# Inverse roots from ScalarE's square root, a residual add shared by VectorE and GpSimd, stores by batch, and picked rows laid side by side in DRAM

## The chip, the cores and the metric

The kernel runs on one core of a Trainium2 chip. The metric is the device time of one execution in microseconds; a lower one is better.

## What is computed

The reference is one transformer layer on x of 16 batches, 512 tokens and 128 features, in float32. Both halves have the form "x plus the layer norm of a function of the layer norm of x":

```python
x = x + _layernorm(attn(_layernorm(x)))      # 16 heads of 8, causal, low-rank q, k, v of rank 32
x = x + _layernorm(ffn(_layernorm(x)))       # a shared GEGLU expert, and 12 routed ones of which each token takes 2

def _layernorm(x, axis=-1, eps=1e-05):
    m = jnp.mean(x, axis=axis, keepdims=True)
    v = jnp.var(x, axis=axis, keepdims=True)
    return (x - m) / jnp.sqrt(v + eps)
```

So there are four layer norms. Each needs, for every token, the inverse root of a variance. The change touches the first (on the input) and the fourth (on the output of the feed-forward half).

## The kernel before, in words

A tile is 128 tokens on the 128 partitions, with the features along the free dimension. A batch has NT = 4 tiles, a pair of batches has R = 8, and the whole input, 64 tiles, stays in SBUF as x_sb. Each engine has its own instruction list, written out by hand in program order, and semaphores hold the lists together; nothing is reordered at run time. The kernel runs in five stages.

**First layer norm and projections.** x arrives in four groups of 2, 2, 4 and 8 batches (X_LOADS, line 295). For each group VectorE takes statistics (line 1349), joins them to mean and variance (line 1359), and adds epsilon (line 1370). GpSimd raises the result to the power -0.5 (inverse_root, lines 130 to 132, called at 640), and VectorE multiplies by minus the mean (line 1372, shift1). After that ScalarE and VectorE normalise the rows of a batch (lines 806 and 1379), TensorE turns them (line 1000), ScalarE copies the turned rows (line 781), TensorE projects v (line 1015), and ScalarE copies v (line 786). ScalarE's list has two copies of the projection weights (lines 775 and 776) ahead of its first normalisation, and runs through the batches in the order of lines 810 to 826; batch 8 is the first that needs the fourth group. TensorE's list starts the attention loop (line 1087 is its first product) only when the batches up to 7 are done.

**Attention**, 64 steps of four heads; **shared expert and routing**, by batch; and **routed experts**, 76 tiles of 256 tokens, bound by TensorE's products of lines 1296, 1297 and 1308. The change does not touch their instructions. In the routing stage each token's row gets a tag, which says where the row that an expert makes of it will lie in ys_dram (iota at line 597, written into the rows at line 924). In the expert stage GpSimd stores 128 rows at a time at these places with an indirect DMA (line 746). ScalarE's table of functions is loaded before the first copy, and later before each change between Gelu and Exp.

**The last stage** (lines 559 to 579, 751 to 765, 968 to 977, 1322 to 1332, 1708 to 1733) works by pairs of batches, n from 0 to 7:

- SP picks the pair's rows from ys_dram, two DMAs of 512 KB (line 565), into one of three buffers; pick n+3 is issued when TensorE has summed pair n (line 573).
- GpSimd adds the two picked rows of each token, in two halves of 4 tiles (line 757).
- TensorE sums the shared expert's output and the picked sum in PSUM, by an identity matrix (lines 1329 and 1331), half by half.
- VectorE takes statistics of the sums (line 1714), joins them (1718), adds epsilon (1721); GpSimd makes the inverse root (line 765, which is line 132 in the profile); VectorE makes the shift in two small steps (1730 and 1733).
- ScalarE normalises the 8 tiles (line 975) into one of two buffers of final.
- VectorE adds x (line 1725), and SP stores both batches of the pair with one DMA of 512 KB (line 577).

The order of each list matters here. GpSimd's is: picked add of pair 0, then for each n the picked add of n+1 and the power of n. VectorE's is, for each n from 0 to 9: statistics, moments and epsilon of pair n; the add of x for pair n-2; the shift of pair n-1.

## Time and profile before

| | |
|---|---|
| three runs, us | 1233.49 median (1232.48 to 1238.64) |
| the profiled execution's own time, us | 1235.84 |
| its span, first to last instruction, us | 1234.1 |
| mean granted TensorE clock | 0.955 |
| TensorE busy | 1064.0 us, 86% of the span |
| VectorE busy | 845.6 us, 69% |
| ScalarE busy | 753.4 us, 61% |
| GpSimd busy | 656.6 us, 53% |
| DMA | 110.45 MB, 90 GB/s in the mean |

The profile is of one execution; its span is 1.7 us shorter than that execution's time, and that time is 2.4 us above the median of the runs. PE is TensorE's matrix products, PEld its weight loads, DVE is VectorE, ACT ScalarE, POOL GpSimd, SP the queue that issues most DMAs. L1714 is line 1714 of the kernel. In a timeline or chain the first number is the start in us from the span's start and the second the duration; in brackets stands how long the engine had been idle, and what ended that. The granted clock is a share of the full speed.

### The profile page before, as it was taken

What the parts mean: (1) busy time and instruction counts of PE and PEld (TensorE: products, weight loads), DVE (VectorE), ACT (ScalarE), POOL (GpSimd) and SP (SyncE); (2) the same over time, 40 slices, a digit from 0 to 9 for tenths busy, and PEclk for the clock granted to TensorE, in tenths of its full rate; (3) what the DMA queues carried; (4) which work ended last, traced back from release to release, by engine and by line L of the source; (5) the groups of instructions that cost most, each with busy time, mean ns of one, the idle gap of its engine ahead of it and who ended that gap; (6) DMA issues with size and microseconds to landing.
All of it is one profiled execution on the core that took longest, in us unless ns stands there. A gap on an engine that the chain in (4) does not pass through costs nothing.

```text
span 1234.1 us, 31898 instructions
## 1 busy us (share of the span) xinstructions
PE 1064.0 (86%) x8452; PEld 615.4 (50%) x8452; DVE 845.6 (69%) x2394; ACT 753.4 (61%) x1311; POOL 656.6 (53%) x1201
## 2 busy tenths in 40 slices
PE   4689999999999999988878998749999999999763
PEld 2543333333333333322356665328888888888621
DVE  6677778787778777777288887315666666666456
ACT  4677777677777676766536566316666666666425
POOL 3146666666666666664305777742444444444465
PEclk9799999999999999999868999879999999999988
DMA  8213333333333333333251111132222222222184
GB/s 222 75 55 105 98 88 99 91 92 102 98 92 95 89 92 103 96 108 106 72 180 36 55 54 56 53 95 55 63 66 61 61 61 62 63 65 64 40 259 150
DMA packets 138685, 110.45 MB, mean 90 GB/s; under 512 B 32395, under 2 KB 130754, under 8 KB 138434
## 3 DMA queue, kind: packets, MB, share of 16 engines
q1 hardware_dynamic: 127394, 89.28, 26.0%
q0 software_dynamic: 8960, 18.63, 4.2%
q10 hardware_dynamic: 2272, 1.86, 0.5%
q8 instruction: 25, 0.41, 0.1%
q14 instruction: 34, 0.28, 0.1%
HBM read 57.65 MB, written 52.89 MB: 90 GB/s over the span
## 4 chain that ended last, share of the span: by engine, by line
PE 62%; DVE 11%; issue 10%; POOL 9%; ACT 4%; DMA 3%; SPq 1%; ACTq 1%; DVEq 0%; POOLq 0%
PE ps L1151 11%; PE ps L1296 8%; PE ps L1297 8%; PE ps L1308 8%; POOL xs_dram L736 6%; DVE maxima L1430 5%; PE ps L1079 5%; PE ps L1110 5%; PE ps L1070 2%; PE ps L1087 2%; PE ps L1133 2%; PE ps L1284 1%; ACT outT_area L865 1%; PE ps L1316 1%; POOL pT_area L132 1%
## 5 line engine op out<-in xcount | busy, mean ns | idle before, releaser
L1430 DVE TENSOR_REDUCE maxima<-ps 128x8 f32<-128x1024 f32 x320 | 386.9, 1222 | 118.6 <-PE ps L1079 108.6
L858 ACT ACTIVATE pT_area<-ps 128x1024 f32<-128x1024 f32 x320 | 327.3, 1025 | 144.1 <-PE ps L1110 143.5
L746 POOL DMA_INDIRECT ys_dram<-quad_area,place_cur x152 | 145.5, 957 | 204.4 <-issue 159.8
L644 POOL TENSOR_SCALAR_AFFINE_SELECT pT_area<-pT_area 128x256 f32<-128x256 f32 (+1 forms) x448 | 190.4, 439 | 110.1 <-ACT pT_area L858 109.2
L1151 PE MATMUL ps<-pT_area,quad_area 128*32 128x512 f32 (+3 forms) x2048 | 191.3, 447 | 0.0
L736 POOL DMA_INDIRECT xs_dram<-quad_area,idx_cur x128 | 122.9, 960 | 89.2 <-issue 88.0
L1110 PE MATMUL ps<-quad_area 64*128 64x512 bf16 (+3 forms) x1024 | 124.8, 302 | 25.3 <-DVE maxima L1430 21.5
L1296 PE MATMUL ps<-quad_area 128*128 128x256 f32 x456 | 137.0, 382 | 1.3 <-ACT quad_area L944 1.3
L1297 PE MATMUL ps<-quad_area 128*128 128x256 f32 x456 | 136.4, 381 | 0.0
L1686 DVE SCALAR_TENSOR_TENSOR quad_area<-ps,be_cur,xnT 128x256 f32<-128x256 f32 x228 | 103.2, 481 | 48.1 <-ACT xnT L952 45.5
L952 ACT ACTIVATE xnT<-ps,be_cur 128x256 f32<-128x256 f32 x228 | 98.6, 465 | 49.7 <-PE ps L1297 49.6
L1079 PE MATMUL ps<-quad_area 61*128 61x128 bf16 (+2 forms) x1792 | 127.2, 245 | 0.0
L1308 PE MATMUL ps<-quad_area,outT_area 128*128 128x256 f32 x456 | 111.1, 380 | 0.4 <-DVE outT_area L1690 0.4
L1079 PEld LDWEIGHTS ps<-quad_area 61*128 61x128 bf16 x1792 | 51.3, 95 | 105.0 <-issue 99.5
L1297 PEld LDWEIGHTS ps<-quad_area 128*128 128x128 f32 x456 | 87.2, 191 | 12.0
L1296 PEld LDWEIGHTS ps<-quad_area 128*128 128x128 f32 x456 | 81.4, 192 | 10.0 <-issue 1.9
L1308 PEld LDWEIGHTS ps<-quad_area,outT_area 128*128 128x128 f32 x456 | 80.8, 190 | 8.5 <-DVE outT_area L1690 0.6
L940 ACT ACTIVATE quad_area<-pT_area 128x768 f32 x76 | 64.1, 844 | 25.4 <-issue 25.4
L1110 PEld LDWEIGHTS ps<-quad_area 64*128 64x128 bf16 x1024 | 39.7, 95 | 77.6 <-DVE maxima L1430 61.5
L1087 PE MATMUL ps<-mask_q,ident_bf 64*64 64x512 bf16 x256 | 53.2, 404 | 21.1 <-DVE maxima L1430 6.4
L1151 PEld LDWEIGHTS ps<-pT_area,quad_area 128*32 128x32 f32 x2048 | 40.7, 108 | 58.8 <-issue 54.7
L961 ACT ACTIVATE quad_area<-ps,be_cur 128x256 f32<-128x256 f32 x76 | 36.0, 474 | 53.6 <-PE ps L1308 53.6
(210 smaller groups left out, 1607.4 us busy)
## 6 DMA issues: line engine op xcount, KB each, us to landing
qk_dram<-split_area SPq DMA_DIRECT2D x192, 128.0 KB, 2.3
quad_area<-qk_dram SPq DMA_DIRECT2D x256, 96.0 KB, 2.3
row_area<-xs_dram SPq DMA_DIRECT2D x76, 132.0 KB, 2.2
pT_area<-ys_dram SPq DMA_DIRECT2D x16, 512.0 KB, 4.9
pT_area<-in_L_ffn_We SPq DMA_DIRECT2D x12, 384.0 KB, 7.2
out_dram<-pT_area SPq DMA_DIRECT2D x8, 512.0 KB, 2.9
xs_dram<-row_area SPq DMA_DIRECT2D x6, 528.0 KB, 4.2
ys_dram<-quad_area,place_cur POOLq DMA_INDIRECT x152, 2.2
```

The source lines that it names most:

```text
L644: return pool.affine_select(out=blocks, in_=blocks, compare_op=ALU.is_ge, fill=0.0, base=0, pattern=[[0, count], [1, P]], channel_multipli ...
L736: pool.indirect_dma_start(xs_dram, at, rows_cur[:, b % DEPTH, t, :], None).then_inc(s_scat[par], 16)
L746: pool.indirect_dma_start(ys_dram, at, ys[:, ns % 2, h, :], None).then_inc(s_yst[ns % 2], 16)
L858: act.activation(pT[:, gs % 2, n, :], ps[:, bank:bank + 2, :].rearrange("p a b -> p (a b)"), ACT.Exp).then_inc(s_exp, 1)
L1079: return pe.matmul(ps[:, bank + rg, at:at + keys], rows(2 * rg + head, 0, qt * P, qt * P + P, slot, ROWS - 3), rows(2 * rg + head, 1, firs ...
L1110: last = pe.matmul(ps[:, bank + rg, at:at + w], rows(2 * rg + head, 1, kb * P, kb * P + P, slot, ROWS), rows(2 * rg + head, 0, kb * P, T, ...
L1151: last = pe.matmul(ps[32 * i:32 * i + 32, bank, kb * P:T], v_cur[:, slot, kb, i, :], pT[:, buf, n, 512 * rg + at:512 * rg + at + w], start ...
L1296: pe.matmul(ps[:, ring, 0:RT], w1_cur[:, par, HR + k * P:HR + (k + 1) * P], xsT[:, par, :], start=True, stop=True)
L1297: pe.matmul(ps[:, ring, RT:2 * RT], w1_cur[:, par, k * P:(k + 1) * P], xsT[:, par, :], start=True, stop=True).then_inc(s_he, 1)
L1308: last = pe.matmul(ps[:, YT_BANK, 0:RT], w2_cur[:, par, k * P:(k + 1) * P], hidT[:, par, k, :], start=(k == 0), stop=(k == CHUNKS - 1))
L1430: dve.tensor_reduce(to, ps[:, bank:bank + 2, :].rearrange("p a (j k) -> p a j k", k=P), AX, ALU.max).then_inc(s_mxf, 1)
L1686: dve.scalar_tensor_tensor(out=hidT[:, par, k, :], in0=ps[:, ring, RT:2 * RT], scalar=be_cur[:, ns % 8, k:k + 1], in1=gelE[:, ring, :], op ...
```

## The change

Four things are changed.

- The power on GpSimd goes, and with it the constant minus_half. For the first layer norm ScalarE takes a square root, and VectorE its reciprocal, then one Newton step of three instructions on that, and the shift. For the last one ScalarE takes the root and VectorE the reciprocal, without a Newton step. ScalarE's square root of group k stands at a fixed place in its list: group 0 behind the weight copies, group 1 behind the copy of batch 0, group 2 ahead of batch 4, group 3 ahead of batch 8. In the last stage the root of pair n+1 stands ahead of the normalisation of pair n.
- The add of x is halved: VectorE adds it for the first batch of a pair, GpSimd for the second, when ScalarE has normalised that half. GpSimd's list becomes, for each n from 0 to 9: picked add of pair n; add of x for the second batch of pair n-2.
- Each batch is stored by a DMA of its own (256 KB), the first one when VectorE has added x, the second when GpSimd has.
- The tags change so that in ys_dram the 16 rows that one partition picks for a pair lie side by side; a pick then reads 4 KB per partition and DMA in one run, where it read 4 runs of 1 KB.

```diff
-ROOT1_OPS = 2
+ROOT1_OPS = 6
-def inverse_root(pool, y, v, exponent):
-    return pool.tensor_tensor(y, v, exponent[:, 0:v.shape[-1]], ALU.pow)
...
@@ SP, last stage
             def pick(n):
+                of_pair = ys_dram[2 * R * P * n:2 * R * P * (n + 1)].rearrange("(p a r) c -> p a (r c)", p=P, a=2)
                 for h in range(2):
-                    at = 2 * (R * n + NT * h) * P
-                    sp.dma_start(picked[:, n % 3, NT * h:NT * h + NT].rearrange("p t k c -> p t (k c)"),
-                                 ys_dram[at:at + 2 * NT * P].rearrange("(t p k) c -> p t (k c)", p=P, k=2)).then_inc(s_pick[n % 3], 16)
+                    sp.dma_start(picked[:, n % 3, NT * h:NT * h + NT].rearrange("p t k c -> p (t k c)"),
+                                 of_pair[:, h]).then_inc(s_pick[n % 3], 16)
...
                 if n >= 2:
-                    sp.wait_ge(s_fin, n - 1)
-                    sp.dma_start(out[2 * n - 4:2 * n - 2].rearrange("b (t p) c -> p (b t) c", p=P), final[:, n % 2]).then_inc(s_out[n % 2], 16)
+                    for h in range(2):
+                        sp.wait_ge(s_fin[h], n - 1)
+                        sp.dma_start(out[2 * n - 4 + h].rearrange("(t p) c -> p t c", p=P),
+                                     final[:, n % 2, NT * h:NT * h + NT]).then_inc(s_out[n % 2], 16)
@@ GpSimd
-            pool.iota(tag_i[:, BLANKS:BLANKS + 2 * TILES], pattern=[[1, 2], [2 * P, TILES]], base=0, channel_multiplier=2)
+            pool.iota(tag_i[:, BLANKS:BLANKS + 2 * TILES], pattern=[[1, 2], [2 * R * P, B // 2], [2, R]], base=0, channel_multiplier=2 * R)
-            pool.memset(minus_half[:], -0.5)
-            for k, (first, last_b) in enumerate(X_LOADS):
-                tiles = slice(NT * first, NT * last_b)
-                pool.wait_ge(s_root1, ROOT1_OPS * k + 1)
-                inverse_root(pool, rstd1[:, tiles], root1[:, 0, tiles], minus_half).then_inc(s_pow1, 1)
...
-            add_picked(0)
-            for n in range(PAIRS):
-                ring = n % 3
-                if n + 1 < PAIRS:
-                    add_picked(n + 1)
-                pool.wait_ge(s_seedC, SEED_OPS * (n + 1))
-                inverse_root(pool, rstd3[:, ring, :], root3[:, ring, 0, :], minus_half).then_inc(s_newtC, 1)
+            for n in range(PAIRS + 2):
+                if n < PAIRS:
+                    add_picked(n)
+                if n >= 2:
+                    second = final[:, n % 2, NT:R]
+                    pool.wait_ge(s_normal, 2 * n - 2)
+                    pool.tensor_tensor(second, second, pair_of(x_sb, n - 2)[:, NT:R], ALU.add).then_inc(s_fin[1], 1)
@@ ScalarE
+            def root(k):
+                tiles = slice(NT * X_LOADS[k][0], NT * X_LOADS[k][1])
+                act.wait_ge(s_root1, ROOT1_OPS * k + 1)
+                act.activation(root1[:, 1, tiles], root1[:, 0, tiles], ACT.Sqrt).then_inc(s_sqrt1, 1)
+
+            root(0)
             normal_rows(0)
             normal_rows(1)
             keep_xT(0)
+            root(1)
             first_parts(0)
...
             keep_v(1)
+            root(2)
             for b in range(3, LATE):
+                if b + 1 == LATE:
+                    root(3)
                 normal_rows(b + 1)
...
+            def final_root(n):
+                act.wait_ge(s_seedC, SEED_OPS * (n + 1))
+                act.activation(root3[:, n % 3, 1], root3[:, n % 3, 0], ACT.Sqrt).then_inc(s_newtC, 1)
+
+            final_root(0)
             for n in range(PAIRS):
                 par = n % 2
-                act.wait_ge(s_shift, 2 * n + 2)
+                if n + 1 < PAIRS:
+                    final_root(n + 1)
+                act.wait_ge(s_shift, 3 * n + 3)
                 if n >= 2:
-                    act.wait_ge(s_out[par], 16 * (n // 2))
+                    act.wait_ge(s_out[par], 32 * (n // 2))
...
@@ VectorE, first layer norm
+            def inverse(k):
+                tiles = slice(NT * X_LOADS[k][0], NT * X_LOADS[k][1])
+                dve.wait_ge(s_sqrt1, k + 1)
+                y, v, t = rstd1[:, tiles], root1[:, 0, tiles], root1[:, 2, tiles]
+                then(dve.reciprocal(y, root1[:, 1, tiles]))
+                dve.wait_ge(s_root1, roots)
+                then(dve.tensor_tensor(t, y, y, ALU.mult))
+                dve.wait_ge(s_root1, roots)
+                then(dve.scalar_tensor_tensor(out=t, in0=t, scalar=-0.5, in1=v, op0=ALU.mult, op1=ALU.mult))
+                dve.wait_ge(s_root1, roots)
+                then(dve.scalar_tensor_tensor(out=y, in0=t, scalar=1.5, in1=y, op0=ALU.add, op1=ALU.mult))
+                dve.wait_ge(s_root1, roots)
+                then(dve.scalar_tensor_tensor(out=shift1[:, tiles], in0=mv1[:, tiles, 0], scalar=-1.0, in1=rstd1[:, tiles],
+                                              op0=ALU.mult, op1=ALU.mult))
...
@@ VectorE, last stage
                 if n >= 2:
-                    dve.wait_ge(s_normal, n - 1)
-                    dve.tensor_tensor(final[:, n % 2], final[:, n % 2], pair_of(x_sb, n - 2), ALU.add).then_inc(s_fin, 1)
+                    first = final[:, n % 2, 0:NT]
+                    dve.wait_ge(s_normal, 2 * n - 3)
+                    dve.tensor_tensor(first, first, pair_of(x_sb, n - 2)[:, 0:NT], ALU.add).then_inc(s_fin[0], 1)
                 if 1 <= n <= PAIRS:
                     ring = (n - 1) % 3
                     dve.wait_ge(s_newtC, n)
+                    dve.reciprocal(rstd3[:, ring], root3[:, ring, 1]).then_inc(s_shift, 1)
+                    dve.wait_ge(s_shift, 3 * n - 2)
```

In VectorE's list of the first layer norm, inverse(k) stands right behind the moments of group k. ScalarE counts s_normal after each half of a pair, and the waits on it are doubled to match.

## Rows read from the trace of the kernel before

**Rows 1.** The page, chain that ended last, its shares by engine.

```profile
PE 62%; DVE 11%; issue 10%; POOL 9%; ACT 4%; DMA 3%; SPq 1%; ACTq 1%; DVEq 0%; POOLq 0%
```

**Rows 2.** The chain in order of time, first stretch: start, duration, what.

```profile
28.63 2.91 POOL pT_area L132
...
31.56 0.17 DVE pT_area L1372
...
40.48 5.43 POOL pT_area L132
```

**Rows 3.** ScalarE's timeline, where batch 8 is normalised.

```profile
46.17 0.88 ACT L806 ACTIVATE row_area<-x_sb,pT_area 128x128 f32<-128x128 f32 x2 [4.23 <-DVE pT_area L1372]
```

**Rows 4.** The chain in order of time, last stretch.

```profile
1172.98 4.76 DMA pT_area<-ys_dram
...
1179.13 2.08 PE ps L1331 x2
1181.21 1.71 PE ps L1329 x2
1182.91 1.66 PE ps L1331 x2
...
1193.09 1.69 DVE st L1714 x8
...
1194.80 0.65 DVE pT_area L1718 x8
...
1195.48 0.18 DVE pT_area L1721
...
1195.73 2.55 POOL pT_area L132
1198.28 1.24 POOL pT_area L757
...
1199.57 1.12 PE ps L1331 x2
1200.69 0.86 PE ps L1329 x2
1201.55 0.87 PE ps L1331 x2
...
1204.84 1.05 DVE pT_area L1721
...
1229.41 1.22 DVE pT_area L1725
```

**Rows 5.** ScalarE's groups by line: table loads, and an 8-column instruction (busy, mean ns).

```profile
L887 ACT ACT_TABLE_LOAD x7 | 9.0, 1283 | 0.1
...
L887 ACT ACTIVATE v_all<-v_all 128x8 f32<-128x8 f32 x8 | 1.7, 208 | 0.1
...
L772 ACT ACT_TABLE_LOAD x1 | 1.3, 1283 | 1.8 <-issue 1.8
```

**Rows 6.** Windows: us, busy PE, PEld, DVE, ACT, POOL; granted clock, DMA share, GB/s.

```profile
48.30:54.40 6.10, 6.04 (x41) 4.58 (x42) 2.69 (x4) 2.43 (x6) 0.00 (x0) 0.50 0.03 0
549.60:553.00 3.40, 3.31 (x36) 1.50 (x38) 1.23 (x1) 1.51 (x2) 0.76 (x3) 0.51 0.73 204
628.20:650.00 21.80, 19.67 (x87) 16.75 (x88) 19.19 (x123) 9.02 (x21) 0.00 (x0) 0.50 0.17 56
```

**Rows 7.** Timeline of the last stretch, first statistics of pair 1 and first normalisation.

```profile
1188.03 1.68 DVE L1714 BATCH_NORM_STATS2 st<-ps 128x6 f32<-128x128 f32 x8 [0.87 <-PE ps L1331]
...
1191.74 2.90 ACT L975 ACTIVATE pT_area<-ps,pT_area 128x128 f32<-128x128 f32 x8 [26.76 <-DVE pT_area L1733]
```

**Rows 8.** TensorE's timeline, two products after a long wait.

```profile
549.69 0.60 PE L1087 MATMUL ps<-mask_q,ident_bf 64*64 64x512 bf16 x1 [2.84 <-DMA quad_area<-qk_dram]
...
628.27 1.12 PE L1208 MATMUL ps<-ident,quad_area 128*128 128x128 f32 x4 [4.67 <-ACT quad_area L914]
```

**Rows 9.** DMA issues of the last stretch: count, KB each, median us to landing.

```profile
out_dram<-pT_area SPq DMA_DIRECT2D x8, 512.0 KB, 2.9
```

More of the change, by code:

```diff
@@ L298, in build @@
         s_latT = sem("latT_done"); s_latT_sb = sem("latT_copied"); s_wmul = sem("w_multiplied"); s_wsb = sem("w_ready")
-        s_stats = sem("ln_stats"); s_aggr = sem("ln_moments"); s_root1 = sem("ln_root_steps"); s_pow1 = sem("ln_roots_ready"); s_xn = [sem(f"xn_half{n}_ready") for n in range(2)]
+        s_stats = sem("ln_stats"); s_aggr = sem("ln_moments"); s_root1 = sem("ln_root_steps"); s_sqrt1 = sem("ln_roots_ready"); s_xn = [sem(f"xn_half{n}_ready") for n in range(2)]
         s_xT = sem("xT_done"); s_xT_sb = sem("xnT_ready"); s_vp = sem("v_projected"); s_vsb = sem("v_ready")
@@ L330, in build @@
         s_wt = sem("weight_steps"); s_added = sem("picked_added"); s_sum = sem("routed_sums"); s_shift = sem("shift_ready"); s_normal = sem("normalised"); s_pick = [sem(f"rows_picked{n}") for n in range(3)]
-        s_st3 = sem("stats3"); s_seedC = sem("seedC"); s_newtC = sem("newtonC"); s_fin = sem("final_steps")
+        s_st3 = sem("stats3"); s_seedC = sem("seedC"); s_newtC = sem("newtonC"); s_fin = [sem(f"final_half{n}_ready") for n in range(2)]
         s_out = [sem(f"out_stored{n}") for n in range(2)]
@@ L966, in _ @@
             expert_steps(act, expert_tile)
+            def final_root(n):
+                act.wait_ge(s_seedC, SEED_OPS * (n + 1))
+                act.activation(root3[:, n % 3, 1], root3[:, n % 3, 0], ACT.Sqrt).then_inc(s_newtC, 1)
+            final_root(0)
             for n in range(PAIRS):
                 par = n % 2
-                act.wait_ge(s_shift, 2 * n + 2)
+                if n + 1 < PAIRS:
+                    final_root(n + 1)
+                act.wait_ge(s_shift, 3 * n + 3)
                 if n >= 2:
-                    act.wait_ge(s_out[par], 16 * (n // 2))
-                for t in range(R):
-                    last = act.activation(final[:, par, t, :], summed(n, t), ACT.Identity,
-                                          scale=rstd3[:, n % 3, t:t + 1], bias=shift[:, n % 3, t:t + 1])
-                last.then_inc(s_normal, 1)
+                    act.wait_ge(s_out[par], 32 * (n // 2))
+                for h in range(2):
+                    for t in range(NT * h, NT * h + NT):
+                        last = act.activation(final[:, par, t, :], summed(n, t), ACT.Identity,
+                                              scale=rstd3[:, n % 3, t:t + 1], bias=shift[:, n % 3, t:t + 1])
+                    last.then_inc(s_normal, 1)
         @block.tensor
@@ L1322, in _ @@
             for n in range(PAIRS):
-                ge(pe, s_normal, n - 3)
+                ge(pe, s_normal, 2 * (n - 3))
                 for h in range(2):
@@ L1351, in statistics, with then @@
                 stats += 1
+            def then(ins):
+                nonlocal roots
+                roots += 1
+                ins.then_inc(s_root1, 1)
             def moments(k):
-                nonlocal roots
                 tiles = range(NT * X_LOADS[k][0], NT * X_LOADS[k][1])
@@ L1362, in moments @@
                 tiles = slice(tiles.start, tiles.stop)
-                y, v = rstd1[:, tiles], root1[:, 0, tiles]
-                def then(ins):
-                    nonlocal roots
-                    roots += 1
-                    ins.then_inc(s_root1, 1)
-                then(dve.tensor_scalar(v, mv1[:, tiles, 1], EPS, None, ALU.add))
-                dve.wait_ge(s_pow1, k + 1)
-                then(dve.scalar_tensor_tensor(out=shift1[:, tiles], in0=mv1[:, tiles, 0], scalar=-1.0, in1=y, op0=ALU.mult, op1=ALU.mult))
+                then(dve.tensor_scalar(root1[:, 0, tiles], mv1[:, tiles, 1], EPS, None, ALU.add))
+            def inverse(k):
[12 more added lines that the diff above has]
+                                              op0=ALU.mult, op1=ALU.mult))
             def normal_rows(b):
@@ L1396, in _ @@
             moments(0)
+            inverse(0)
             normal_rows(0)
@@ L1400, in _ @@
             moments(1)
+            inverse(1)
             first_rests(0)
@@ L1409, in _ @@
             moments(2)
+            inverse(2)
             statistics(3, LATE, B)
             moments(3)
+            inverse(3)
             dve.wait_ge(s_w2, 160)
```

7 lines of the change are left out of this document (3 added, 4 removed).

## The prediction

> **What bounds the kernel now.** I read the chain that ended last first, as shares of the span [rows 1]: TensorE carries 62% of it, VectorE 11%, GpSimd 9%. GpSimd's part is two things, the scatters of the routing stage, which the change leaves alone, and the power instruction of line 132 that makes the inverse roots, which it removes. So only two stretches can move: the first 46 us, where the roots of the first layer norm stand in the chain, and the last 62 us, after the experts. The expert loop and the attention loop between them keep their instructions; the new places of the rows in DRAM change only the numbers in one table, which GpSimd fills in the same three instructions as before, and the rows that the experts store stay 512 bytes each, so I cost that part at nothing: TensorE's expert products cover those stores.
>
> In the first stretch the chain [rows 2] shows the third root (16 columns, 2.91 us) and the fourth (32 columns, 5.43 us) on the path. ScalarE then waits 4.23 us for the fourth before batch 8 [rows 3], so without it ScalarE would be free at 46.17 - 4.23 = 41.94.
>
> In the last stretch I followed the chain from one pair of batches to the next but one [rows 4]: statistics 1.69, moments 0.65, epsilon 0.18, power 2.55, then GpSimd's add for two pairs later 1.24, then TensorE's sum 1.12 + 0.86 + 0.87, then statistics again. With the handovers this is 9.4 us, and 10.2 where the epsilon takes 1.04, for **two** pairs, because GpSimd's list puts the add of pair n+2 behind the power of pair n. Neither ScalarE's 2.90 us a pair nor the DMA is in that loop.
>
> **The change, part by part.**
>
> *Early roots.* Power and shift become one Sqrt on ScalarE and five small VectorE instructions. An 8-column ScalarE instruction takes 0.21 [rows 5], each of the five about what the 8-column epsilon takes, 0.18 [rows 4]: with handovers 1.3 us. Group 0: its Sqrt stands behind ScalarE's two weight copies; today the normalisation starts right behind them, because GpSimd made the root beside TensorE's weight product. That cover is gone: +1.3. Group 1 has no such price, since VectorE and ScalarE both wait for TensorE there. Group 2: from the start of its power to the end of its shift it takes 3.1 now (28.63 to 31.73), then 1.3: -1.8, so the fourth group's statistics start 0.5 earlier. Group 3: its Sqrt stands in ScalarE's list behind the copies of batch 6, so it starts at 41.94 - 0.5 = 41.4, though its variances are ready by 39.9, and batch 8 starts at 42.7 instead of 46.17. GpSimd, freed of the powers, has only its blank rows there, ahead of their use. **Early sum -3.4.** Bounds: a table load for Sqrt between the copies and the first Sqrt costs 1.28 [rows 5], which makes it -2.1; I take none, as the one load at the start, before the first copy, served copies, Identity and Exp alike, so loads are chosen for what follows and stand ahead of a wait. A load before the first Exp lies in ScalarE's wait there, while VectorE's maxima are the path: 0 to 0.6, taken as 0. On the other side TensorE runs at clock 0.50 for 6.1 us from 48.3, after its long wait [rows 6]; if the shorter wait kept the clock up, 3 us more would be gained.
>
> The Trainium skill (ScalarE: Activation LUTs, What ACT_TABLE_LOAD costs) counts a switch of set as 1283 ns and a drain of about 1380 ns; the row agrees with the 1283 and shows 0.1 us of idle around seven loads, so the drain is not seen here. By the page's figure a load at the first Sqrt would leave the early sum at -0.7.
>
> *Late roots.* The Sqrt of pair n+1 is issued before the normalisation of pair n, so it is ready one step early, and the power leaves GpSimd. Its load of the table lies in ScalarE's 26.8 us without work before the first normalisation [rows 7]: nothing.
>
> *The add of x, halved.* VectorE's half is half of 1.22 = 0.62; GpSimd's half has the shape of its picked add, 1.24. But GpSimd's list is now: add picked(n), then wait until **both** halves of pair n-2 are normalised, add x for n-2, then add picked(n+1). So everything that follows on GpSimd waits for ScalarE, and TensorE and the statistics of pair n+1 wait for GpSimd. The new loop: statistics 1.69 + moments 0.65 + epsilon 0.18 + VectorE's half 0.62 + reciprocal and two shifts 0.56 + normalisation 2.90 [rows 7] + GpSimd's half 1.24 + picked add 1.24 + TensorE 2.85 = 11.9, with handovers 12.2 for two pairs. The statistics of pair 1 start at 1188.03 [rows 7], and nothing before them changes. Three turns (the first without VectorE's half, 11.6) bring those of pair 7 to 1188.0 + 36.0 = 1224.0. Then 3.9 to its shifts' place in VectorE's list, two normalisations back to back 5.8, GpSimd's half 1.24: the last add ends at 1235.0, where it ends at 1230.63 now (1229.41 + 1.22): **+4.3**.
>
> *TensorE's clock in that loop.* TensorE is free at 1188.0 with pair 1, sums pair 2 and the ready half of pair 3 at 0.86 a half-product until 1192.3, and then waits for GpSimd until 1196.7: 4.4 us, and as long again in each turn. After waits of 2.84 and 4.67 us [rows 8] the granted clock is 0.51 and 0.50 [rows 6], the lower of its levels, 1.2 GHz. The same sums at that level took 2.08 + 1.71 + 1.66 = 5.45 instead of 2.85 [rows 4]: +2.6. The least I can read is 1.65, from the 3.4 us at 0.51 [rows 6]. I take 2.6, as it is the same line, for three turns: **+7.8**.
>
> *Stores and picks.* A store of 512 KB lands in 2.9 us [rows 9]; the last one is now half of that, which saves between 0 and 1.45. I take 0.4, nearer to nothing, as issue and landing stay. The first pick, 4.76 us [rows 4], could gain from its longer runs; as its rows and bytes are the same, I take 0.1 of a bound of 0 to 0.5. The later picks are issued two pairs ahead of their use. SP's eight more store issues stand in front of picks that are early by several us: nothing.
>
> **Sum:** -3.4 + 4.3 + 7.8 - 0.5 = **+8.2 us**. The profiled execution took 1235.84 (span 1234.1), so 1244.0 for the like of it; the median of the runs is 1233.49, 2.4 below, so the forecast is 1241.7.
>
> **The rivals.**
>
> *The clock stays up* (0.2). The late loop's sums are short and the waits between them could leave the clock at its upper level, as the 0.86 half-products of today show it between shorter waits [rows 4]. Then the 7.8 falls away: +0.4, 1233.9, and with the early wait kept warm as well 1231. This is the case that is not slower; it is decided by whether TensorE's wait of 4.4 us lowers the clock.
>
> *Small VectorE steps wait for GpSimd* (0.15). The epsilon of 8 columns takes 0.18 alone and 1.04 when it starts while GpSimd adds [rows 4]. GpSimd now adds three times a pair instead of twice, and the shift's two-tensor steps are in the loop: up to 1.2 a turn, of which TensorE's slow sums hide a part: +1 to +3.6, around 1244. The Trainium skill (SBUF — State Buffer, Who interferes with whom) says that a VectorE instruction with two SBUF inputs and a GpSimd instruction that reads SBUF block each other whole; the power's 2.55 behind VectorE's add agrees, and for the tiny shifts no row shows it. By it this case would be sure, at some 1244.
>
> *Sqrt's load is exposed* (0.1). 1.28 at the first Sqrt and up to 0.6 before Exp: 1243.3.
>
> *The order on GpSimd costs nothing* (0.05). If the picked adds ran far enough ahead, the step would be VectorE's 3.9 us a pair instead of 5.1: the late stretch would lose some 7 us and the early one 3.4, and the time would be about 1222. Against it stands the list itself: three pairs of buffers, and the wait in front of each add.
>
> **How the numbers follow.** The forecast has 0.5. Its own range is 1238 to 1245, from 1.65 or 2.6 a turn and -2.1 or -6.4 early. A measurement of this kernel can tell about 0.5%, 6.2 us, from no change: slower means above 1239.7. The forecast lies above that in about two of three of its own outcomes (0.33), the second rival nearly always (0.14), the third mostly (0.08): 0.55. Faster, below 1227.3, is the last rival and a little of the first: 0.06. The rest is 0.39. The range, 1232.5 to 1246.5, leaves out the fast case, the warmest clock, and the worst blocking.
>
> **What would show it.** Right: batch 8 normalised near 42.7; in the late stretch a chain that runs ScalarE's normalisation, GpSimd's add of x, GpSimd's picked add, TensorE, with the statistics of pair 3 starting near 1202 less 3.4, and turns of 14 to 15 us per two pairs; the granted clock at 0.5 after each of TensorE's waits; GpSimd idle for ScalarE in front of its add of x. Wrong: turns of 12 us with the clock at 1.00; turns shorter than 10; a table load between the weight copies and the first normalisation; epsilon or shift rows of 1 us in each turn.

## The result, and the profile after

The changed kernel took 1248.56 us in the median of four runs (1245.33 to 1251.12), the kernel before 1233.74 beside it (1232.48 to 1238.64): a ratio of 1.0111, 95% interval 1.0074 to 1.0148. The forecast was 1241.7 with a range up to 1246.5, so the direction was right and the size too small. The profiled execution is the fastest of the four, 1245.33 us, with a span of 1243.5.

First the last stage by itself, cut at the same three events in both kernels: from the first pick to the statistics of pair 1, from there to the statistics of pair 7, and on to the end. Windows of the kernel before (us, busy PE, PEld, DVE, ACT, POOL; granted clock, DMA share, GB/s):

```profile
1172.56:1188.03 15.47, 8.90 (x15) 3.90 (x16) 2.49 (x17) 0.00 (x0) 5.76 (x5) 0.62 0.76 246
1188.03:1217.79 29.76, 22.16 (x48) 8.24 (x46) 26.42 (x120) 14.72 (x41) 29.08 (x19) 1.00 0.73 226
1217.79:1234.10 16.31, 0.00 (x0) 0.00 (x0) 6.65 (x24) 8.45 (x24) 2.58 (x2) 0.63 0.43 129
```

The same of the changed kernel:

```profile
1172.01:1187.49 15.48, 8.77 (x15) 3.90 (x16) 2.50 (x18) 0.21 (x1) 7.46 (x6) 0.62 0.72 247
1187.49:1229.21 41.72, 27.12 (x48) 10.38 (x46) 26.15 (x126) 18.45 (x54) 20.31 (x16) 0.84 0.55 173
1229.21:1243.50 14.29, 0.00 (x0) 0.00 (x0) 5.37 (x26) 5.90 (x17) 2.52 (x2) 0.58 0.37 110
```

The start is the same to 0.01 us. The middle, three turns of two pairs, is 12.0 us longer, and TensorE is busy 5.0 us more there for the same 48 products, at a lower granted clock (0.84 instead of 1.00). The end is 2.0 shorter. In sum the stage goes from 61.5 to 71.5: **+10.0**. The first pick starts 0.55 earlier than before, which is all that the 1172 us ahead of it gained in this execution.

One turn of the middle in the chain of waits of the changed kernel, which answers to [rows 4]:

```profile
1201.46 1.70 DVE st L1738 x8
...
1203.18 0.65 DVE pT_area L1742 x8
...
1203.86 0.17 DVE pT_area L1745
1204.03 0.59 DVE pT_area L1750
1204.62 0.12 DVE pT_area L1754
...
1204.77 0.18 DVE pT_area L1757
...
1204.97 0.18 DVE pT_area L1760
...
1205.17 2.91 ACT pT_area L984 x8
...
1208.15 1.26 POOL pT_area L755
1209.41 1.23 POOL pT_area L747
...
1210.69 1.80 PE ps L1340 x2
1212.49 1.71 PE ps L1338 x2
1214.19 1.05 PE ps L1340 x2
...
1215.26 1.70 DVE st L1738 x8
```

It is read from pair 3 (1201.46) to pair 5 (1215.26). Where the kernel before went from the epsilon over GpSimd's power to GpSimd's picked add, this one goes over VectorE's half add and shift, ScalarE's whole normalisation (L984), GpSimd's add of x (L755) and only then the picked add (L747). The three turns take 13.97, 13.80 and 13.95.

TensorE in that turn, timeline and windows:

```profile
1196.47 2.07 PE L1340 MATMUL ps<-pT_area,ident 128*128 128x512 f32 x2 [4.73 <-POOL pT_area L747]
1210.69 1.80 PE L1340 MATMUL ps<-pT_area,ident 128*128 128x512 f32 x2 [4.97 <-POOL pT_area L747]
```

```profile
1187.46:1191.70 4.24, 4.24 (x10) 1.54 (x9) 3.71 (x24) 1.32 (x5) 0.00 (x0) 1.00 0.95 315
...
1196.42:1201.50 5.08, 5.03 (x7) 2.23 (x8) 0.05 (x2) 2.90 (x8) 3.27 (x3) 0.57 0.15 45
```

It waits 4.7 to 5.0 us for GpSimd, and the granted clock, 1.00 ahead of the wait, is 0.57 in the sums behind it, near the lower of its two levels (1.2 GHz).

The first stretch: ScalarE's timeline, which answers to [rows 3], and two pieces of the chain:

```profile
11.54 1.28 ACT L804 ACT_TABLE_LOAD   x1
12.84 0.21 ACT L804 ACTIVATE pT_area<-pT_area 128x8 f32<-128x8 f32 x1
14.12 1.65 ACT L796 ACTIVATE row_area<-x_sb,pT_area 128x128 f32<-128x128 f32 x4 [1.07 <-DVE pT_area L1391]
...
44.51 0.88 ACT L796 ACTIVATE row_area<-x_sb,pT_area 128x128 f32<-128x128 f32 x2 [1.32 <-DVE pT_area L1391]
```

```profile
56.39 2.60 another core or an unknown queue
...
71.69 1.28 ACT L859
```

The table is loaded at the first root, behind the weight copies, and again at the first Exp (71.69), where it stands on the chain; what each of the two costs is worked out below. Batch 8 is normalised at 44.51, 1.66 earlier than before. At 56.39 stands a wait that the kernel before does not have at that length.

The shares of the chain by engine, beside [rows 1], and the stores from the DMA issues, beside [rows 9]:

```profile
PE 61%; issue 10%; DVE 10%; POOL 8%; ACT 5%; DMA 2%; SPq 1%; ACTq 1%; DVEq 0%; another core or an unknown queue 0%; POOLq 0%
...
out_dram<-pT_area SPq DMA_DIRECT2D x16, 256.0 KB, 2.4
```

Over the whole span GpSimd loses 1% of the chain and ScalarE gains 1%; what decides lies in a stage of 6% of the span, and such shares don't show it. A store of half the size lands in 2.4 instead of 2.9.

### The profile page after: what moved, and what is told of

It is laid out like the page before. It is cut to its first block, busy times and chain, and to the rows that moved or that the text cites. A ratio compares the mean times of both kernels' runs of the same rounds, so it can differ in the third digit from the quotient of the medians.

```text
span 1243.5 us, 31940 instructions
## 1 busy us (share of the span) xinstructions
PE 1064.8 (86%) x8452; PEld 613.9 (49%) x8452; DVE 848.6 (68%) x2418; ACT 760.0 (61%) x1326; POOL 638.0 (51%) x1196
## 4 chain that ended last, share of the span: by engine, by line
PE 61%; issue 10%; DVE 10%; POOL 8%; ACT 5%; DMA 2%; SPq 1%; ACTq 1%; DVEq 0%; another core or an unknown queue 0%; POOLq 0%
PE ps L1160 11%; PE ps L1305 8%; PE ps L1306 8%; PE ps L1317 8%; POOL xs_dram L726 6%; PE ps L1088 5%; DVE maxima L1454 5%; PE ps L1119 5%; PE ps L1079 2%; PE ps L1096 2%; PE ps L1142 2%; PE ps L1293 1%; ACT outT_area L866 1%; PE ps L1325 1%; PE ps L1340 1%
## 5 line engine op out<-in xcount | busy, mean ns | idle before, releaser
L1454 DVE TENSOR_REDUCE maxima<-ps 128x8 f32<-128x1024 f32 x320 | 387.0, 1223 | 121.8 <-PE ps L1088 106.9
L1119 PE MATMUL ps<-quad_area 64*128 64x512 bf16 (+3 forms) x1024 | 125.4, 303 | 26.6 <-DVE maxima L1454 23.2
L1119 PEld LDWEIGHTS ps<-quad_area 64*128 64x128 bf16 x1024 | 39.8, 95 | 78.9 <-DVE maxima L1454 62.7
L644 POOL CAST m_part<-m_neg 128x16 bf16<-128x16 f32 x64 | 12.6, 196 | 124.7 <-DVE m_neg L1461 115.0
```

The costliest lines, as they stand in the source:

```text
L1119: last = pe.matmul(ps[:, bank + rg, at:at + w], rows(2 * rg + head, 1, kb * P, kb * P + P, slot, ROWS), rows(2 * rg + head, 0, kb * P, T, ...
L1454: dve.tensor_reduce(to, ps[:, bank:bank + 2, :].rearrange("p a (j k) -> p a j k", k=P), AX, ALU.max).then_inc(s_mxf, 1)
```

## The experiments

All were timed beside runs of the kernel before. Runs of one kernel spread over 6 to 12 us, and much of that comes ahead of the last stage: the first pick of the changed kernel stands at 1172.01 in one profile and at 1176.85 in another. So each experiment is read in its stage first, in the median second. "The stage" is the time from the first pick to the end, "turns" the time from the statistics of pair 1 to those of pair 7 (29.76 before, 41.72 after).

**The change again, `again`.** No edit.

> The changed kernel once more, to size its spread. Its first four times lay between 1245.3 and 1251.1 us, and the profiled one was the lowest. If the loss is the turn of 14 us per two pairs in the last stage and nothing else, the median comes to about 1246 and the ratio to 1.010; if something outside that profile costs more, such as a different clock in the middle stages, the median stays near 1249 and this second profile shows where.

1246.86 us, ratio 1.0074 (1.0044 to 1.0103). Stage 71.6. The loss is there again, and it is the same in the stage to 0.1.

**GpSimd's list, `order`.** The picked add of the next pair goes ahead of the add of x:

```diff
+            add_picked(0)
             for n in range(PAIRS + 2):
-                if n < PAIRS:
-                    add_picked(n)
+                if n + 1 < PAIRS:
+                    add_picked(n + 1)
                 if n >= 2:
```

> GpSimd's list puts the picked add of pair n+1 ahead of the add of x for pair n-2; nothing else is changed. Theory A (the list's order makes the turn): the turn now spans three pairs, so a pair costs about 4.3 us instead of 7, TensorE never waits 4.7 us, its clock stays at 1.00 there, the statistics of pair 7 start some 15 us earlier, and the kernel takes 1229 to 1233, below the kernel before. Theory B (the shared add is what hurts: small VectorE steps of 1.0 to 1.2 us behind GpSimd's adds): GpSimd adds as often as before, so those steps stay long and the gain is 4 us at most, about 1243.

1236.85 us, ratio 1.0001 (0.998 to 1.0023): the loss is gone, by moving one call and nothing else. Stage 61.7, turns 30.93. So the order of GpSimd's list is the cause, and the clock went with it (0.94 in the turns). But 1229 to 1233 was not reached. VectorE's timeline shows what took the place of the ring, and GpSimd's below it why:

```profile
1195.58 0.68 DVE L1751 TENSOR_TENSOR pT_area<-pT_area,x_sb 128x512 f32<-128x512 f32 x1
1196.18 0.20 DVE L1755 RECIPROCAL pT_area<-pT_area 128x8 f32<-128x8 f32 x1
1196.41 1.09 DVE L1758 SCALAR_TENSOR_TENSOR pT_area<-pT_area 128x8 f32<-128x8 f32 x1
1197.54 1.18 DVE L1761 TENSOR_TENSOR pT_area<-pT_area,moved 128x8 f32<-128x8 f32 x1
1198.64 1.67 DVE L1739 BATCH_NORM_STATS2 st<-ps 128x6 f32<-128x128 f32 x8
```

```profile
1196.21 1.27 POOL L756 TENSOR_TENSOR pT_area<-pT_area,x_sb 128x512 f32<-128x512 f32 x1 [3.24 <-ACT pT_area L985]
1197.44 2.48 POOL L747 TENSOR_TENSOR pT_area<-pT_area 128x512 f32<-128x512 f32 x2
```

The two 8-column shift steps, 0.17 each alone, end when GpSimd's add in flight ends, and VectorE has no idle time between them and the next statistics. Its own list is the step, 5.52 us a pair.

**VectorE adds all of x, `whole`.** In two halves; GpSimd only adds picked rows.

```diff
-                    first = final[:, n % 2, 0:NT]
-                    dve.wait_ge(s_normal, 2 * n - 3)
-                    dve.tensor_tensor(first, first, pair_of(x_sb, n - 2)[:, 0:NT], ALU.add).then_inc(s_fin[0], 1)
+                    for h in range(2):
+                        of_half = slice(NT * h, NT * h + NT)
+                        half_of = final[:, n % 2, of_half]
+                        dve.wait_ge(s_normal, 2 * n - 3 + h)
+                        dve.tensor_tensor(half_of, half_of, pair_of(x_sb, n - 2)[:, of_half], ALU.add).then_inc(s_fin[h], 1)
```

> VectorE adds x for both batches of a pair, in two steps; GpSimd only adds the picked rows. Roots, stores by batch and the layout stay. Theory A: GpSimd runs ahead, the step is VectorE's list, 1.69 + 0.65 + 0.18 + 1.36 + 0.56 and handovers, 4.8 us a pair, the last stage ends about 13 us earlier than in the changed kernel: 1232 to 1236. Theory B: the same sign, but the epsilon and the two-input steps still wait for the picked adds, about 1 us a pair more: 1238 to 1241.

1236.16 us, ratio 0.9996 (0.9976 to 1.0015), just above the range of theory A. Stage 59.4, turns 30.18; 1.0 of what the stage is shorter than before lies in its first part. Without GpSimd's add of x the ring over GpSimd is gone. But the small steps do wait, as theory B had it: one epsilon step takes 1.02, shift steps up to 1.12 and 1.18.

**TensorE kept at work, `warm`.** Four extra products, whose results are overwritten, ahead of the wait for the picked add of pairs 3, 5 and 7:

```diff
+                    if h == 0 and n in (3, 5, 7):
+                        for _ in range(4):
+                            pe.matmul(ps[:, bank + 1, :], ident[:], shared_y, start=True, stop=True)
                     pe.wait_ge(s_added, 2 * n + h + 1)
```

> The changed kernel with four extra products of 0.86 us in TensorE's wait before pairs 3, 5 and 7 (into a bank that the next product overwrites, so the result is the same). Theory A with the clock as a term: the clock stays up, the sums of these pairs take 2.85 us instead of 4.5 to 5.0, three turns of about 12.2 instead of 13.9, 5 us less, about 1242. If the clock is no cause: no change, about 1247. If TensorE's extra products are late themselves, up to 1 us a turn is lost.

1248.15 us, ratio 1.009 (1.0057 to 1.0123), and a stage of 71.1: next to nothing gained in the end. But the first turn shows the clock term by itself, VectorE's and TensorE's timelines:

```profile
1185.34 1.68 DVE L1741 BATCH_NORM_STATS2 st<-ps 128x6 f32<-128x128 f32 x8 [0.87 <-PE ps L1343]
...
1197.20 1.68 DVE L1741 BATCH_NORM_STATS2 st<-ps 128x6 f32<-128x128 f32 x8 [2.91 <-PE ps L1343]
```

```profile
1189.43 3.60 PE L1341 MATMUL ps<-y_sb,ident 128*128 128x512 f32 x8
1194.32 1.12 PE L1343 MATMUL ps<-pT_area,ident 128*128 128x512 f32 x2 [1.30 <-POOL pT_area L747]
```

TensorE waits 1.30 instead of 4.73, its granted clock is 1.00 in the sums behind that wait, and the turn takes 11.86 instead of 13.97: 2.1 less, which is what the slow sums cost there (2.12). The next turns took 13.52 and 15.82; in the last one the extra products (3.43) stand in the chain themselves, and from pair 2 to pair 6 the chain runs through the even pairs, with shift steps of 1.01 and 1.20.

**No small step with two operands in SBUF, `order_one` and `whole_one`.** On `order` and on `whole`: the epsilon becomes the bias of ScalarE's root, ScalarE makes minus the mean, and VectorE makes the shift column by column:

```diff
-                    dve.tensor_scalar(root3[:, ring, 0], mv3[:, ring, :, 1], EPS, None, ALU.add).then_inc(s_seedC, 1)
...
+                act.activation(root3[:, n % 3, 0], mv3[:, n % 3, :, 0], ACT.Identity, scale=-1.0)
+                act.activation(root3[:, n % 3, 1], mv3[:, n % 3, :, 1], ACT.Sqrt, bias=eps_col[:]).then_inc(s_newtC, 1)
...
+                    for t in range(R):
+                        last = dve.tensor_scalar(shift[:, ring, t:t + 1], root3[:, ring, 0, t:t + 1], rstd3[:, ring, t:t + 1],
+                                                 of_pair[:, t:t + 1], ALU.mult, ALU.add)
```

> The kernel of the run `order` (picked add of the next pair ahead of GpSimd's add of x), in which no small VectorE step of the last stage reads two SBUF operands or runs the 8-column epsilon: ScalarE's root takes epsilon as its bias and ScalarE also makes minus the mean, and VectorE makes the shift in eight one-column steps with the inverse root as a scalar operand. Theory A: `order` is no faster than before because its step is VectorE's own list, 5.52 us a pair, of which 1.10 and 1.18 are the two shift steps that stand until GpSimd's running add is over (0.17 each when alone). Then the step becomes 1.69 + 0.65 + 0.59 + 0.12 + about 0.65 = 3.7, with handovers 3.9 to 4.2; six turns less 1.3 to 1.6 each make the last stage 8 to 10 us shorter than in `order` (61.7 from the first pick to the end), so 52 to 54, and the time about 1227 to 1230. Theory B: the step of `order` is set by GpSimd's list or by the picks, and VectorE's steps only fill the time; then the step stays above 5 us and the time at 1235 to 1238.

1235.97 us, ratio 1.0 (0.9979 to 1.0021): a miss. Stage 60.5, turns 28.60.

> The kernel of the run `whole` (VectorE adds all of x, GpSimd only the picked rows) with the same replacement of the small steps. Theory A: in `whole` the epsilon took up to 1.02 and the shift steps up to 1.13 and 1.18, some 5 to 6 us over the pairs above their lengths alone; the eight one-column steps cost about 0.3 a pair more than the two they replace, 2.4, and the epsilon's 0.17 a pair falls away, 1.4. So the last stage falls from 59.4 to 54 to 56, and the time to about 1231 to 1233. Theory B: those blocked steps lie beside ScalarE's normalisations and cost nothing; time unchanged at 1235 to 1237.

1240.59 us, ratio 1.0029 (1.001 to 1.0048), stage 65.5, turns 32.91: slower than `whole`, where the forecast was a gain. No small step is held up any more, but their replacement was priced wrongly. VectorE's timeline of `order_one`, with GpSimd adding all the while:

```profile
1196.08 1.54 DVE L1760 TENSOR_SCALAR pT_area<-pT_area,moved 128x1 f32<-128x1 f32 x8
```

From the first of the eight steps of one column to the next statistics it is 1.46, 0.18 each and as long as one step of eight columns alone, not the 0.65 I had taken from the eight moments. VectorE's larger steps still wait in both kernels: one add of x takes 1.50 in `order_one`, where the others take 0.66, and two of the pairs of adds in `whole_one` take 2.53 and 2.66, where the others take 1.48. One turn of `order_one` has GpSimd's two adds in its chain again. `whole_one` also shows a second ring, in its chain:

```profile
1201.59 2.29 ACT pT_area L982 x7
...
1204.52 0.69 DVE pT_area L1748
1205.21 0.12 DVE pT_area L1752
...
1205.54 1.37 DVE pT_area L1756 x7
...
1206.93 2.29 ACT pT_area L982 x7
```

VectorE's list has the add of x for pair n-2 ahead of the shift for pair n-1. The add waits for ScalarE's normalisation of n-2, and the next normalisation waits for that shift: 5.34 us a pair. How much of this is the ring isn't shown: VectorE waits only some 0.2 us a pair in it, so its own list fills about 5.1. In `whole`, with two steps of 0.18 in place of the eight, the chain stays on VectorE's list, 4.17 a pair where no step is held up.

**Only the order of VectorE's list, `shift_first`.** On `whole`, reciprocal and shift go ahead of the two adds of x (the block `if 1 <= n <= PAIRS` is moved above `if n >= 2`).

> The run `whole` with one thing moved: VectorE makes the reciprocal and the shift of pair n-1 ahead of its adds of x for pair n-2, as in `best`; epsilon and shift stay VectorE's small steps with two SBUF operands. It tells apart what made `best` short. Theory A (the order of VectorE's list does: in `whole` ScalarE's normalisation waits for a shift that stands behind adds which wait for the normalisation before): that loop goes, the turns between the statistics of pair 1 and pair 7 fall from 30.2 to 25 to 27.5, against 25.0 in `best`, and the time is 1228 to 1232. Theory B (the move of the shift to GpSimd does: the small steps still stand behind GpSimd's picked adds, 1.0 to 1.2 each instead of 0.18): the turns stay at 29 to 32 and the time at 1234 to 1237.

1234.15 us, ratio 0.9982 (0.9961 to 1.0003); stage 59.0, turns 30.46, so theory B. ScalarE no longer waits for that add, but VectorE's own list is full again: epsilon steps of 0.95 and 0.85, shift steps of 1.08 to 1.19 in four of its pairs.

**Both, `best`.** On `whole`: epsilon as the root's bias, the reciprocal ahead of the adds, the two shift steps on GpSimd, which adds picked rows three pairs ahead, and the root's table loaded first:

```diff
+            for n in range(3):
+                add_picked(n)
             for n in range(PAIRS):
-                add_picked(n)
+                ring = n % 3
+                pool.wait_ge(s_rec, n + 1)
+                pool.tensor_tensor(root3[:, ring, 2], mv3[:, ring, :, 0], rstd3[:, ring], ALU.mult).then_inc(s_shift, 1)
+                pool.wait_ge(s_shift, 2 * n + 1)
+                pool.tensor_tensor(shift[:, ring], pair_of(moved, n), root3[:, ring, 2], ALU.subtract).then_inc(s_shift, 1)
+                if n + 3 < PAIRS:
+                    add_picked(n + 3)
```

> A version that takes out of the last stage what the runs so far showed to stand in it: VectorE adds all of x in two halves (the run `whole`); the epsilon is the bias of ScalarE's root, so its step falls away; the two small shift steps go to GpSimd, which then only adds picked rows, up to three pairs ahead; VectorE makes the reciprocal ahead of its adds of x, so that ScalarE's normalisation does not stand behind them; and the root's table is loaded first (the run `sqrt_first`). Theory A (the step of the last stage is the order of the lists and the small steps that stand behind the other engine's add): VectorE's list is 1.69 + 0.65 + 0.12 + 1.19 = 3.7, and with the time for which GpSimd's adds and VectorE's adds stand for each other 3.9 to 4.5 a pair, against 5.11 in before and 5.35 in `whole_one`; the last stage takes 53 to 57 instead of 61.5, and the time is 1229 to 1233. Theory B (the step is ScalarE's normalisation with its handovers, or the picks): turns of 5 us and more, and a time of 1235 or above.

1223.94 us (1222.09 to 1229.9), ratio 0.9911 (0.9884 to 0.9938): faster than both kernels, and by more than I expected. Windows of its last stage, and GpSimd's steps:

```profile
1171.40:1186.89 15.49, 8.66 (x15) 3.89 (x16) 2.32 (x16) 0.30 (x1) 7.46 (x6) 0.63 0.73 247
1186.89:1211.85 24.96, 21.92 (x48) 8.20 (x46) 21.07 (x113) 15.76 (x46) 17.82 (x22) 1.00 0.85 269
1211.85:1224.90 13.05, 0.00 (x0) 0.00 (x0) 6.52 (x25) 8.79 (x25) 1.81 (x5) 0.57 0.53 161
```

```profile
1192.85 0.54 POOL L757 TENSOR_TENSOR pT_area<-pT_area 128x8 f32<-128x8 f32 x1 [0.51 <-DVE pT_area L1755]
...
1204.94 0.20 POOL L757 TENSOR_TENSOR pT_area<-pT_area 128x8 f32<-128x8 f32 x1
```

The stage takes 53.5 instead of 61.5, the turns 24.96 instead of 29.76, and the granted clock is 1.00 throughout them. Another 0.9 lies in the first 90 us. On GpSimd a shift step takes 0.20, or 0.54 beside VectorE's add. This is a bundle of five edits to `whole`, and no run separates them; `shift_first` shows only that the order of VectorE's list is not enough. One step from pair to pair is still long (6.45), because ScalarE waits for a store to free its buffer:

```profile
1204.08 2.90 ACT L992 ACTIVATE pT_area<-ps,pT_area 128x128 f32<-128x128 f32 x8 [2.69 <-DMA out_dram<-pT_area]
```

**The early roots.** `sqrt_first` adds an unused root of one column at the head of ScalarE's list to the changed kernel; `early_pow` is the changed kernel with GpSimd's powers back in the first layer norm; `early_only` is the kernel before with the early roots alone.

```diff
+            act.wait_ge(s_ident, 1)
+            act.activation(early_root[:], ident[:, 0:1], ACT.Sqrt)
```

> The changed kernel with one more square root (one column, unused) at the head of ScalarE's list, so that the table that holds the root is loaded before the weight copies. Theory A (the load at the first root costs its 1.28 early, but what the early stretch gains is lost again before the attention loop runs evenly): the first normalisation starts at 12.8 instead of 14.1, batch 8 up to 1.3 earlier than 44.5, the second round of maxima in the attention loop still at 59 to 60; the time as that of the changed kernel, 1246 to 1248. Theory B (the early gain carries through): the time 1.3 below the changed kernel's. If the load comes again at the first root, nothing moves at all, and table loads are placed by another rule than the last function used.

1244.36 us, ratio 1.0081 (1.0055 to 1.0108). The load leaves the first root, which now starts at 11.23 instead of 12.84; batch 8 is at 43.10 instead of 44.51, and the first score product at 45.30 instead of 46.71. What remains of the 1.41 at the product that the changed kernel has at 90.20 is 1.08 (89.12): carried through so far. The second theory holds, as far as 1 us can be told from the traces; the medians can't tell it.

> The changed kernel with the early roots as before: GpSimd's power for the first layer norm, and no root and no Newton step there. The last stage stays as changed. Theory A (the early part carries about -0.6 to the end): batch 8 at 46.2, first score product at 48.4, the last stage 71.5 from the first pick to the end as in the changed kernel, and the time within 1 us of the changed kernel's. Theory B (the early part is worth what batch 8 gained, 1.7): the time 1.7 above the changed kernel's. Whichever holds, the loss of the change must stay, since it lies in the last stage: 1246 to 1250.

1247.68 us, ratio 1.0094 (1.0071 to 1.0116), stage 72.9. The loss stays, as expected. That product comes at 91.86, 1.66 after the changed kernel's and 2.25 after the one of before (89.61), though up to there this run has the instructions of before.

> The kernel before with the early roots of the change alone (ScalarE's root, VectorE's reciprocal and Newton step for the first layer norm); the last stage, its powers on GpSimd, the stores and the layout as before. Theory A: the early part gains 1.66 up to the first score product (46.7 against 48.36), and then a wait of 2 to 5 us on TensorE's side appears at 56 to 60, where the kernel before has 0.83, and takes it back; the last stage is that of before (61.5 from the first pick to the end); the product that before has at 89.61 comes at 89.5 to 91, and the time is that of before within 1.5 us: 1234 to 1237. Theory B (the wait at 56 to 60 belongs to the changed last stage's longer code, not to the early part): the product comes at 88.0 and the time is 1.7 below before. In both cases no run of this kernel shows the loss of the change: ratio below 1.004.

1236.94 us, ratio 1.0006 (0.9987 to 1.0024), stage 61.4. The product comes at 88.44, 1.17 ahead of before, with a wait of 2.15 on the chain at 56.59. So at 90 us the early roots are worth 1.2 us in a kernel with the old last stage and 1.7 in one with the new, by one profile each, and neither theory had it right: the wait comes with either part of the change (`early_pow` has 2.12), and it takes back part of the gain in `early_only` and all of it in the changed kernel.

**The layout, `layout`.** Tags and picks of the change on the kernel before.

> The kernel before with the changed tags and picks alone: the rows of one partition side by side in DRAM, one run of 4 KB per partition and DMA. Theory A: a pick moves the same rows and bytes and is early anyway: the first pick takes 4.7 to 5.0 us (4.76 in before, 4.94 in the changed kernel), the last stage stays at 61.5 and the time within 0.3% of before. Theory B (longer runs pay): the first pick takes 4.3 or less and the last stage is 0.4 shorter.

1235.67 us, ratio 1.0011 (0.9993 to 1.0029). The first pick took 4.96, no less than before. The stage took 60.6, and the turns 29.77; the 0.9 by which the stage is shorter lies wholly ahead of the statistics of pair 1 (14.52 instead of 15.47). In that part the granted clock is 0.66 instead of 0.62 and TensorE is busy 7.79 instead of 8.90, as in `whole`. The changed kernel, with the same tags and picks, takes 15.48 there, so the 0.9 is not the layout's, and no gain from longer runs is seen.

## Why the prediction was wrong in size

**The ring on GpSimd: right.** The chain names the links of the forecast in their order. Without the slow sums the turns are 11.85, 12.09 and 12.26, for 11.6, 12.2 and 12.2 in the forecast. `order` and `whole` remove it and the loss.

**TensorE's clock: right in kind, too dear.** The three sums took 4.97, 4.56 and 4.54 instead of the 2.85 of [rows 4]: 2.12 + 1.71 + 1.69 = 5.5, not 7.8. The term failed at "The same sums at that level took 2.08 + 1.71 + 1.66 = 5.45": the first sums of the stage stay slow through a third half-product (1.66), these do only in part (1.19, 1.05, 0.87). `warm` shows 2.1 for the first turn directly.

So the last stage was forecast at 4.3 + 7.8 - 0.5 = +11.6 and came to +10.0. Its end is 2.0 shorter, where the forecast had 2.2 (1.8 up to the last add, and 0.4 of the store).

**The early sum, -3.4: the step that failed.** Two parts of it were wrong. The first is "I take none", said of the table load, from one load that served all functions. The trace shows a load of 1.28 at the first root, behind the weight copies. Batch 8 is normalised at 44.51, where the forecast had 42.7: 1.28 of the 1.8 is that load, 0.3 is weight copies that came that much later in this execution, and 0.25 is root and steps on 32 columns, which took 1.55 and not 1.3. So the gain is 1.7 there. The Trainium skill (ScalarE: Activation LUTs, What ACT_TABLE_LOAD costs) would add a drain of about 1380 ns to each load; here the load of 1.28 follows the copy within 0.02 us and the root follows the load within 0.02, so the trace has the 1283 and no drain.

The second load, ahead of the first Exp, was rightly taken as 0 within its bound of 0.6: from the product at 67.61 to the one at 76.92 it is 9.31, and 9.16 in the kernel before, where no load stands, so it costs some 0.15.

The other part that was wrong is "only two stretches can move", which counts the way from batch 8 to the later products at nothing. The same events in both kernels, in us:

| event | before | changed | ahead by |
|---|---|---|---|
| batch 8 normalised | 46.17 | 44.51 | 1.66 |
| VectorE's maxima ahead of the wait at 56 (L1430 before, L1454 changed) | 57.72 | 54.88 | 2.84 |
| its maxima behind that wait | 60.12 | 59.07 | 1.05 |
| TensorE turns rows of a later batch (L1000 before, L1009 changed) | 67.17 | 67.61 | -0.44 |
| a score product behind the first Exp (L1110, L1119) | 76.33 | 76.92 | -0.59 |
| the product at 90 us | 89.61 | 90.20 | -0.59 |

First the changed kernel gains: its granted clock is 1.00 from 50.5 to 56, where before has 0.50 until 54.4 [rows 6]. Then comes the wait at 56 to 60 (TensorE's idle time 2.42 instead of 0.63), and behind it TensorE's clock is low, which costs another 1.5. Before first, then the changed kernel:

```profile
60.81 1.13 PE L1015 MATMUL ps<-w_qkv,y_sb 128*128 128x128 f32 x8 [0.63 <-ACT v_all L786]
61.00:67.00 6.00, 5.72 (x61) 4.35 (x60) 4.78 (x11) 5.34 (x13) 0.82 (x4) 1.00 0.02 4
```

```profile
59.75 1.17 PE L1024 MATMUL ps<-w_qkv,y_sb 128*128 128x128 f32 x8 [2.42 <-ACT v_all L776]
60.00:64.00 4.00, 4.00 (x30) 3.20 (x30) 2.77 (x7) 2.81 (x6) 0.83 (x4) 0.59 0.02 4
```

So the -3.4 came to +0.6: the changed kernel stands 0.6 *behind* before at the product of 90 us. The early roots by themselves are a gain (1.2 to 1.7, by `early_only` and `early_pow`); what takes it away comes with the new last stage, whose instructions run only 1100 us later (`early_pow` is 2.25 behind). What makes the wait is **open**: the profile names no releaser on this core. As VectorE's idle time ahead of its maxima at 57 to 60 it is 2.0 to 4.8 us in every profile of a program whose early or last stage has other instructions than before (twelve of them), 0.67 in before and 1.11 in `layout`, which has before's instructions. No run changed the length of an engine's list alone.

**Stores and picks, -0.5: nothing.** The last store takes 3.55 from the last add to the end, 3.47 before; the first pick 4.94, before 4.76.

**Sum.** The median is 6.9 above the forecast of 1241.7, in three pieces. In the traces the forecast for the like of the profiled execution was 1244.0, and the changed kernel's took 1245.33: 1.3. That this is small is luck: the early stretch was 4.0 too good in the forecast, the last stage 1.6 too bad, and 1.1 came back between 90 us and the first pick, a stretch whose instructions the change leaves alone. The second piece, 2.4, is a term of the sum that failed: "2.4 below" carried over that before's profiled execution lay 2.4 above its median, as if the changed kernel's would too. The third, 3.2, is that it lay below its median instead, as the fastest of four. So 5.6 of the 6.9 is the spread of executions, and the range should have been wider by that alone. The second measure of the same program has a ratio of 1.0074 with an interval of 1.0044 to 1.0103, in which the 1.0066 of the forecast lies; which of the two medians is nearer the truth, four and seven runs don't say. Small slips of the working (1.04 for the epsilon's 1.05, -3.4 for -3.47, +4.3 for +4.37) move nothing.

**The rivals.** The clock did not stay up. The load at the first root came true, the one ahead of Exp cost 0.15 and not 0.6. The small steps did wait for GpSimd (1.00 and 1.18 at 1194 to 1196, in the even pairs), but beside the ring and so at no cost; once the ring is gone they are what bounds `order`. The Trainium skill (SBUF — State Buffer, Who interferes with whom) had said that a VectorE step with two SBUF inputs and a GpSimd step that reads SBUF block each other: the trace agrees, from 0.17 to 1.18. The cheap order on GpSimd isn't in the changed kernel; with the list turned round (`order`) it gave 1236.85, not 1222, since the small steps stood in its way. `best`, where they don't and GpSimd adds nothing of x, gave 1223.94.

## What to carry to other kernels

An instruction that waits for the end of a pipeline, put into the list of an engine ahead of one that feeds its start, closes a ring: count the ring, not the engines' loads. Here GpSimd was busy 7 us less in the last stage and VectorE 1.5 less, and the stage grew by 16%. When such a ring is opened, look at once for the next: short steps that stand behind the other engine's long ones, and adds that wait in front of steps for which others wait. Compare stages between the same two events when whole runs spread by more than the effect, and don't take one profiled execution's distance from its median over to another kernel. And follow an early gain to a later event that both kernels share before it is counted: here 1.7 us at 44 us were gone at 67.

## What the runs showed of the hardware that I had not expected

- A VectorE shift step of one column takes as long as one of eight columns alone (0.18 in `order_one`), while eight moments in a row take 0.65: the number of columns alone doesn't give the price of such a step.
- GpSimd does an 8-column multiply or subtract of two operands in 0.20 us (`best`), where its power of the same shape took 1.64 to 2.55 (the kernel before).
- ScalarE's table load stands directly ahead of the first instruction of the new set, behind the last one of the old, though the engine was idle for 1.74 us ahead of the copies before it. One unused root at the head of the list moves the load off the path (`sqrt_first`).
- TensorE's granted clock was 1.00 behind a wait of 1.30 us that stood behind four extra products (`warm`), and 0.57 to 0.63 behind waits of 4.7 to 5.0. Behind a wait of 2.4 at 56 to 60 it was 0.59 in the changed kernel's profile (60 to 64) and 1.00 in that of `again`, the same program: waits of this length went either way.
